# A three-layer feature-crossing kernel: layer 2's products in row tiles of 32, and two transfers routed anew

## The edit

Three things change together.

- Layer 2's products: `x2r` and `blk` hold the samples so that each 32 rows are two samples. One matmul of 128 rows and 320 columns becomes four matmuls of 32 rows and 80 columns, each on its own rows of the array and into its own bank. They come in three bursts per group (6, 6 and 4 sets of four) at slots 28, 68 and 108 rather than one product every fourth slot. A burst uses one bank of the ring, `post_ps`, `a_ps` and `z_ps`; ScalarE copies each bank out once per burst. In the last group the bursts alternate between two sets of four banks, and VectorE does half the copies.
- x2 goes to DRAM in five pieces and comes back as `x2r` in three transfers, where 32 transfers per group went from SBUF to SBUF. `blk` takes 8 transfers rather than 16.
- The rotations are read from `xt` in SBUF, one transfer for each rotation of 39 rows; the store to `xt_rows` is gone. Some slots of layer 0's steps move with this.

```diff
-NARR = 8
+ROWS = 32
+RT = P // ROWS
+PAIR = BLK // RT
+BURSTS = ((0, 6), (6, 12), (12, 16))
+PIECES = ((0, 4), (4, 8), (8, 12), (12, 15), (15, 16))
...
-A_AT = -10
+A_AT = -7
-Z1_AT = [5 + 3 * c for c in range(CHUNKS)]
+Z1_AT = [3 + 3 * c for c in range(CHUNKS)]
...
-P2_SLOT = [27 + 4 * t for t in range(NBLK)]
-S2_SLOT, S2_PER_SLOT = 114, 2
+P2_SLOT = (28, 68, 108)
+S2_SLOT, S2_PER_SLOT = 116, 2
...
-XP_T_SLOT = (93, 99, 158, SLOTS + 2)
+XP_T_SLOT = (93, 103, 158, SLOTS + 36)
+PIECE_SLOT = (54, 94, 134, SLOTS + 3, SLOTS + 11)
...
+        def burst_banks(g, w, s):
+            if g < GROUPS - 1:
+                return u_bank(g + 1, s, w), post_ps, a_ps, z_ps
+            return (post_ps, a_ps, z_ps, x1_ps) if w % 2 else tuple(u_ps)
...
-                for t in range(NBLK):
-                    sp.dma_start(x2r[half * rows:(half + 1) * rows, t, :],
-                                 x2[BLK * t:BLK * (t + 1), half * HALF:(half + 1) * HALF, :]
-                                 ).then_inc(arrived[t * len(arrived) // NBLK], 16)
+                for k in range(slabs_of(c)):
+                    r = RPC * c + k
+                    sp.dma_start(x_rot[F * k:F * (k + 1), c, :], xt[r:r + F, n % 2, :]).then_inc(rot_in[c], 16)
...
+                sp.dma_start(x2_rows[g % 2, :, first:end, :], x2[:, first:end, :]).then_inc(x2_out[k], 16)
+            def fetch_x2(g):
+                for k in range(len(PIECES)):
+                    sp.wait_ge(x2_out[k], 16 * (g + 1))
+                rows = x2_rows[g % 2].rearrange("(t b) d m -> (b d) t m", b=BLK)
+                for w, (t, end) in enumerate(BURSTS):
+                    reach(sp, p2_ready, len(BURSTS) * (g - 1) + w + 1)
+                    sp.dma_start(x2r[:, t:end, :], rows[:, t:end, :]).then_inc(x2r_in[w], 16)
...
-                    pe.matmul(banks[t % len(banks)][:, 0:BLK * FX], x2r[:, t, :], blk[:, t, :],
-                              start=True, stop=True).then_inc(p2_ready, 1)
+                    if g < GROUPS - 1:
+                        bank_is_free(pe, g + 1, s, w)
+                        pe.wait_ge(z_lo_ready, CHUNKS * (QUADS * (g + 1) + w + 1))
+                        pe.wait_ge(xt_copied, min(QUADS * (g + 2) + (-1, 0, 2)[w], ALL_QUADS))
+                        reach(pe, p2_copied, RT * (len(BURSTS) * g + w))
...
+                    t, end = BURSTS[w]
+                    for k in range(end - t):
+                        for r, bank in enumerate(burst_banks(g, w, s)):
+                            rows = slice(ROWS * r, ROWS * (r + 1))
+                            last = pe.matmul(bank[:, PAIR * FX * k:PAIR * FX * (k + 1)], x2r[rows, t + k, :], blk[rows, t + k, :],
+                                             start=True, stop=True)
+                    last.then_inc(p2_ready, 1)
...
-                        act.activation(p2[:, :, BLK * t:BLK * (t + 1)],
-                                       banks[t % len(banks)][:, 0:BLK * FX].rearrange("p (b f) -> p f b", f=FX),
-                                       ACT.Copy).then_inc(p2_copied, 1)
+                for w, slot in enumerate(P2_SLOT):
+                    for r, bank in enumerate(burst_banks(g, w, slot)):
+                        if s == slot + 1 + r and (g < GROUPS - 1 or r % 2 == 0):
+                            act.wait_ge(p2_ready, len(BURSTS) * g + w + 1)
+                            copy_pairs(lambda out, x: act.activation(out, x, ACT.Copy), w, r, bank).then_inc(p2_copied, 1)
...
+            for w, slot in enumerate(P2_SLOT):
+                for r, bank in enumerate(burst_banks(GROUPS - 1, w, slot)):
+                    if r % 2:
+                        dve.wait_ge(p2_ready, len(BURSTS) * (GROUPS - 1) + w + 1)
+                        copy_pairs(dve.tensor_copy, w, r, bank).then_inc(p2_copied_dve, 1)
```

More of the change, by code:

```diff
@@ L35 @@
 ALL_QUADS = GROUPS * QUADS
-HALF = D // 2
 XW = RPC * F + 1
@@ L90 @@
 XP_SLOT = [82 + 4 * q for q in range(QUADS)]
-XP_T_SLOT = (93, 99, 158, SLOTS + 2)
+XP_T_SLOT = (93, 103, 158, SLOTS + 36)
 XT_AFTER = 2
-LAST_HALF_SLOT, Y_SLOT, DENSE_SLOT, HALF_SLOT, BLOCKS_SLOT = 11, 15, 16, 96, 112
+Y_SLOT, DENSE_SLOT, BLOCKS_SLOT = 15, 16, 114
+PIECE_SLOT = (54, 94, 134, SLOTS + 3, SLOTS + 11)
 GATHER_LAST, GATHER_FROM = 7, 10
@@ L144, in build @@
         x2r = sb("x2r", [P, NBLK, M])
-        blk = sb("blk", [P, NBLK, BLK * FX])
+        blk = sb("blk", [P, NBLK, PAIR * FX])
         p2 = sb("p2", [M, FX, P])
@@ L165, in build @@
         w0_twice = nc.dram_tensor("w0_twice", (2, F, 2 * F, M), FP32).ap()
-        xt_rows = nc.dram_tensor("xt_rows", (2 * QUADS, 2 * F, COLS), FP32).ap()
+        x2_rows = nc.dram_tensor("x2_rows", (2, P, D, M), FP32).ap()
         x0_rows = nc.dram_tensor("x0_rows", (P, D, FX), FP32).ap()
@@ L187, in build @@
         rot_in = [sem(f"rot_in{c}") for c in range(CHUNKS)]
-        x2r_in0 = [sem("x2r_in0")]
-        x2r_in1 = [sem(f"x2r_in1_{n}") for n in range(NARR)]
+        x2_out = [sem(f"x2_out{k}") for k in range(len(PIECES))]
+        x2r_in = [sem(f"x2r_in{w}") for w in range(len(BURSTS))]
         y_out = sem("y_out")
@@ L200, in build @@
         xp0_ready = sem("xp0_ready")
-        xt_rows_in = [sem(f"xt_rows_in{k}") for k in range(2)]
         xr_act = sem("xr_act")
@@ L223, in build @@
         p2_copied = sem("p2_copied")
+        p2_copied_dve = sem("p2_copied_dve")
         s2_ready = sem("s2_ready")
@@ L235, in build, with u_bank, bank_is_free, copy_pairs @@
         first_banks = (*u_ps, z_ps)
+        ring = []
+        for abs_slot in range(GROUPS * SLOTS):
+            ring.append((abs_slot, None))
+            if abs_slot >= SLOTS and abs_slot % SLOTS in P2_SLOT:
+                ring.append((abs_slot, P2_SLOT.index(abs_slot % SLOTS)))
+        place = {user: k for k, user in enumerate(ring)}
+        def u_bank(j, s, w=None):
+            return u_ps[place[j * SLOTS + s, w] % RING]
+        def bank_is_free(pe, j, s, w=None):
+            k = place[j * SLOTS + s, w] - RING
+            if k < 0:
+                return
+            slot, pw = ring[k]
+            pj, (pi, pu) = slot // SLOTS, divmod(slot % SLOTS, BANKS)
+            if pw is not None:
+                pe.wait_ge(p2_copied, RT * (len(BURSTS) * (pj - 1) + pw) + 1)
+            elif pu in ACT_BANKS[pi % 2]:
+                pe.wait_ge(act_part, pj * NA + features_before(True, pi, pu + 1))
+            else:
+                pe.wait_ge(dve_part, pj * ND + features_before(False, pi, pu + 1))
+        def burst_banks(g, w, s):
+            if g < GROUPS - 1:
+                return u_bank(g + 1, s, w), post_ps, a_ps, z_ps
+            return (post_ps, a_ps, z_ps, x1_ps) if w % 2 else tuple(u_ps)
+        def copy_pairs(copy, w, r, bank):
+            t, end = BURSTS[w]
+            n = (end - t) * PAIR * FX
+            return copy(p2[:, :, BLK * t:BLK * end].rearrange("g f (t b) -> g t b f", b=BLK)[:, :, PAIR * r:PAIR * (r + 1), :],
+                        bank[:, 0:n].rearrange("g (t b f) -> g t b f", b=PAIR, f=FX))
         block = ctx.enter_context(nc.Block())
@@ L271, in rotations_due @@
                 g, q = divmod(n, QUADS)
-                rows_out = (g - 1) * SLOTS + XP_T_SLOT[q] + XT_AFTER + 1
+                in_xt = (g - 1) * SLOTS + XP_T_SLOT[q] + XT_AFTER + 1
                 for c in range(CHUNKS):
                     product = (n - 2) * QSLOTS + (Z1_AT if n == 2 else Z_AT)[c]
-                    if j * SLOTS + s == max(rows_out, product + 1):
+                    if j * SLOTS + s == max(in_xt, product + 1):
                         yield n, c
@@ L312, in add_up @@
             eng.wait_ge(add_step, done + len(steps))
[L313 to L317, removed]
+            for k, (first, end) in enumerate(PIECES):
+                if i == first:
+                    reach(eng, x2_out[k], 16 * j)
             eng.tensor_tensor(x2[:, i, :], s[:, 0, :], s[:, left, :], ALU.add).then_inc(x2_ready, 1)
@@ L347, in _, with rotate @@
                 sp.dma_start(bt2_sb[:], bt2.rearrange("(k p) -> p k", p=P)).then_inc(mlp_in, 16)
-            def store_xt(n):
+            def rotate(n, c):
                 sp.wait_ge(xt_copied, n + 1)
[L352 to L357, removed]
                 if n > 1:
@@ new lines, in send_x2 @@
+            def send_x2(g, k):
+                first, end = PIECES[k]
+                sp.wait_ge(x2_ready, g * TILES + end)
+                for arrived in x2r_in:
+                    reach(sp, arrived, 16 * (g - 1))
+                sp.dma_start(x2_rows[g % 2, :, first:end, :], x2[:, first:end, :]).then_inc(x2_out[k], 16)
[6 more added lines that the diff above has]
+                    sp.dma_start(x2r[:, t:end, :], rows[:, t:end, :]).then_inc(x2r_in[w], 16)
@@ L372, in blocks @@
             def blocks(g):
                 xp_is_ready(sp, g)
-                reach(sp, blk_in, BLK * 2 * 16 * g)
+                reach(sp, blk_in, BLK * 16 * g)
                 sp.dma_start(x0_rows, xp[:, g % 2, :, XW - FX:XW]).then_inc(x0_rows_in, 16)
```

(64 more changed lines are left out.)

3 lines of the change are left out of this document (removed).

## What the kernel has to compute

```python
x0 = jnp.stack([tbl_f[ids[:, f]] for f in range(39)], axis=1)     # (1024, 39, 16)
xk = x0
for W in (f0, f1, f2):                                            # 39*39, 128*39, 128*39 rows, 128 columns
    z = jnp.einsum('bfd,bgd->bfgd', x0, xk).reshape(b, f * g, d)
    xk = jnp.einsum('bpd,pm->bmd', z, W)
    outs.append(xk)
h = concat([concat(outs, axis=1).sum(axis=-1), dense_ctx], axis=1)
h = relu(h @ W_top1 + b_top1)
h = relu(h @ W_top2 + b_top2)
y = h @ W_top3
```

## The kernel as it stood

| | before |
|---|---|
| time, median of 3 (us) | 1355.34 (1355.29 to 1355.71) |
| the profiled execution's own time / its span (us) | 1356.59 / 1354.8 |
| TensorE matmul busy | 1259.2 us, 93% |
| VectorE busy | 1154.3 us, 85% |
| ScalarE busy | 812.0 us, 60% |
| GpSimd busy | 979.8 us, 72% |
| share of the chain that ended last: TensorE, VectorE, DMA | 76%, 10%, 4% |
| DMA packets, mean rate | 101820, 61 GB/s |

### Its profile

One profiled execution on the slowest core, in us unless ns is written; L12 is line 12 of the kernel. 1 busy time (PEld: TensorE's weight loads), 2 busy tenths in 40 slices (PEclk: granted clock), 3 DMA queues, 4 the chain that ended last, 5 costly groups with the idle time before them and its releaser, 6 DMA issues.

```text
span 1354.8 us, 22347 instructions
## 1 busy us (share of the span) xinstructions
PE 1259.2 (93%) x5973; PEld 1017.0 (75%) x5973; DVE 1154.3 (85%) x3647; ACT 812.0 (60%) x2493; POOL 979.8 (72%) x954
## 2 busy tenths in 40 slices
PE   0399999799999999999999999999999999999987
PEld 0266777578877788777877788777887888788876
DVE  4299999699799997999889897999889998899870
ACT  3155766467466755667566665667556674666542
POOL 7788688677778777886877867886878865465540
PEclk9999999899999999999999999999999999999998
DMA  8322022211222032211222122320322112210101
GB/s 252 82 80 74 17 75 69 72 42 34 75 84 65 15 78 63 80 52 22 75 74 74 29 42 76 83 65 13 78 66 74 49 27 74 80 62 27 31 0 16
DMA packets 101820, 82.78 MB, mean 61 GB/s; under 512 B 45497, under 2 KB 72123, under 8 KB 101617
## 3 DMA queue, kind: packets, MB, share of 16 engines
q1 hardware_dynamic: 90447, 76.23, 19.5%
q0 software_dynamic: 9984, 2.58, 2.5%
q10 hardware_dynamic: 1264, 2.56, 0.6%
HBM read 65.36 MB, written 10.69 MB: 56 GB/s over the span
## 4 chain that ended last, share of the span: by engine, by line
PE 76%; DVE 10%; DMA 4%; issue 3%; POOL 3%; SPq 3%; ACT 1%; DVEq 0%; POOLq 0%
PE u_ps L525 51%; PE x_ps L500 9%; DVE parts L834 6%; PE post_ps L551 5%; PE post_ps L543 4%; POOL xg L430 3%; PE post_ps L560 2%; DVE z_ps L752 2%; DVE z_lo L743 1%; DMA x_rows<-xp 1%; PE post_ps L568 1%; SPq L368 1%; DMA xt_rows<-xt 1%; SPq L363 1%; DMA x2r<-x 1%
## 5 line engine op out<-in xcount | busy, mean ns | idle before, releaser
L834 DVE SCALAR_TENSOR_TENSOR parts<-u_ps,xp,parts 128x128 f32<-128x128 f32 x2816 | 773.6, 340 | 70.4 <-PE u_ps L525 64.7
L310 POOL TENSOR_TENSOR parts<-parts 128x1024 f32<-128x1024 f32 x508 | 621.6, 1224 | 229.4 <-DVE parts L834 131.0
L724 ACT ACTIVATE parts<-u_ps,xp 128x128 f32<-128x128 f32 x1920 | 551.7, 371 | 344.1 <-PE u_ps L525 337.2
L525 PE MATMUL u_ps<-w_hi,x_hi 128*128 128x512 f32 (+1 forms) x1280 | 553.0, 432 | 20.8 <-DVE parts L834 18.1
L525 PE MATMUL u_ps<-w_lo,x_hi 128*128 128x512 f32 (+1 forms) x1280 | 496.4, 388 | 0.0
L525 PE MATMUL u_ps<-w_hi,x_lo 128*128 128x512 f32 (+1 forms) x1280 | 496.3, 388 | 0.0
L430 POOL DMA_INDIRECT xg<-tbl,ids_all x312 | 296.4, 950 | 93.7 <-issue 72.7
L525 PEld LDWEIGHTS u_ps<-w_hi,x_hi 128*128 128x128 f32 x1280 | 241.7, 189 | 110.5 <-DVE parts L834 61.4
L525 PEld LDWEIGHTS u_ps<-w_hi,x_lo 128*128 128x128 f32 x1280 | 240.9, 188 | 48.8
L525 PEld LDWEIGHTS u_ps<-w_lo,x_hi 128*128 128x128 f32 x1280 | 242.5, 189 | 42.3 <-issue 0.2
L658 ACT ACTIVATE z_hi<-z_ps 117x512 fp32r<-117x512 f32 (+1 forms) x217 | 130.9, 603 | 107.8 <-DVE z_ps L752 104.6
(11 more groups left out here) (69 smaller groups left out, 592.5 us busy)
## 6 DMA issues: line engine op xcount, KB each, us to landing
x_rot<-xt_rows SPq DMA_DIRECT2D x186, 234.0 KB
x2r<-x SPq DMA_DIRECT2D x256, 32.0 KB
xg<-tbl,ids_all POOLq DMA_INDIRECT x312
xt_rows<-xt SPq DMA_DIRECT2D x31, 156.0 KB
x_rot<-xt_rows SPq DMA_DIRECT2D x31, 156.0 KB
w_twice<-L_rec_f SPq DMA_DIRECT2D x4, 760.5 KB
x_rows<-xp SPq DMA_DIRECT2D x8, 320.0 KB, 13.2
blk<-x_rows SPq DMA_DIRECT2D x128, 20.0 KB
```

What stands on the lines that cost most here:

```text
L310: eng.tensor_tensor(s[:, to:to + count], s[:, to:to + count], s[:, of:of + count], ALU.add).then_inc(add_step, 1)
L525: last = pe.matmul(out, x1[:, q % 2, r * P:(r + 1) * P], w[:, cols], start=(k == 0), stop=(k == 2))
L724: act.activation(parts[:, i % 2, features_of(True, i, u) + k, :], u_ps[s % RING][:, k * M:(k + 1) * M], ACT.Copy, scale=xp[:, j % 2, i, f: ...
L834: dve.scalar_tensor_tensor(acc, prod, x0, acc, ALU.mult, ALU.add).then_inc(dve_part, 1)
```

## On the chip

The edit cost 0.54% of the run time.

The changed kernel takes 1363.06 us (median of five executions) against 1355.34 us. The ratio is 1.0054, with a 95% interval of 1.0042 to 1.0066: slower by half a per cent. Four of the executions took 1362.88 to 1363.32 us; the fifth took 6644.59 us for a reason that is not known, and the ratio leaves it out.

What follows compares the result with a forecast made beforehand. The prediction took TensorE to bound the kernel where the change acts, with VectorE close behind. From 1355.3 us it subtracted 14 us for the groups and 3 us for the end: 1338 us, 8 times in 10 between 1322 and 1356 us.

Steps and rivals of the forecast that it cites:

- A set of four tiles costs about 0.3 us, and 3.8 us a group become free.: Layer 2's products: four 80-column tiles take 0.3 us against 0.54 us per old product, freeing 3.8 us of TensorE per group.
- Of these, 2 us a group shorten the kernel, because VectorE has 3 us to spare.: Groups with layer 2's products: VectorE's 3 us spare over some 65 us lets 2 us count, seven times, 14 us.
- ScalarE's copies cost part of it.: At the bursts: ScalarE's four copies on end, with the borrowed ring bank, use part of VectorE's 3 us spare.
- Rotations and transfers within the groups were not waited for.: Within the groups: nothing waited for rotations and transfers, so changing them moves nothing.
- The end gains 3 us net.: From x2r's landing to the next step: 11.7 us becomes about 6, less the extra DRAM transfer; net gain 3 us.
- The hop through DRAM: At the end: x2's last piece goes to DRAM and back, one more transfer like the 2.25 us one, 0.64 us issue.
- The named way to a slower kernel, tiles that do not overlap, 0.92 us a set,: Layer 2's small products cost 0.23 us each, 0.38 us more per set, 112 sets: about 1398 us; chance of slower 0.16.

## Review

### Why the prediction was wrong

The prediction was 1338 us, in a range of 1322 to 1356 us, with 0.78 for faster; the kernel took 1363.06 us.

**Main cause.** The kernel became slower because a steady group (one of those in the middle of the run) grew from 155.8 to 158.4 us. In it VectorE has 141 to 142 us of work in every variant, and the group is that plus VectorE's idle time: 13.9 us before, 17.1 us after. That made each steady group 2.6 us longer, and groups 3 to 8 together 12.3 us. The bursts made that idle time: with 13 of a group's 16 sets of four left out of them the group fell back from 158.4 to 155.8 us, while cutting ScalarE's copies to a quarter or less left it at 158.2 us. The starts of the banks show the same by slots: the three stretches of five slots around the bursts took 3.6 us more than before, and the slots from 30 to 94 outside them, from which 14 products with 7.6 us of TensorE's work had gone, only 1.4 us less. Another 0.45 us came from transposes that moved from slot 99 to slot 103, and the later start of the weight products moved 0.9 us from the third quarter to the last, net nothing. That is the whole 2.6 us.

- *A set of four tiles costs about 0.3 us, and 3.8 us a group become free.* Right, rather too careful: 0.22 us a set and 0.25 us a burst, 4.3 us a group instead of 8.6 us, so 4.3 us free.
- *Of these, 2 us a group shorten the kernel, because VectorE has 3 us to spare.* This is the step that failed: instead of 2 us shorter, a steady group became 2.6 us longer. VectorE was rightly seen as close behind, but TensorE, busy for 25.95 of 26 us, was taken for the engine whose time counts, and one discount was put on the difference between removed and added work, though the two stand in different slots. With the old products cut to 80 columns at their old slots, 5.2 us of TensorE's time a group gave 1.8 us. In the bursts, leaving out 2.9 us (13 sets of 0.22 us) gave 2.6 us. So a microsecond of TensorE was worth 0.35 to 0.4 us where the products had been, and 0.9 us where the bursts are. Much of what was freed became idle time of TensorE: 5 us a group rather than 1, in group 6 3.0 us of it waiting for VectorE and 1.6 us for ScalarE to free a bank. A likely reason, which was not isolated: the z products give VectorE 1.4 us each at every fourth slot of a quarter, where it trails TensorE, but none between slots 24 and 35, and there it follows TensorE bank by bank and waits for whatever stands in between. The trace fits this: in slots 0 to 95 of a steady group of the changed kernel VectorE idled 4.3 us behind the two bursts and 0.6 us everywhere else. The bursts have to stand there, since they borrow the banks of the z products.
- *ScalarE's copies cost part of it.* True of 0.2 us a group only. They are slow (1.04 to 1.17 us as the median of a bank, mostly 480 columns; 0.45 us for 320 before) and take 6 us of ScalarE a group that go when they are cut short, but the group got no shorter than that.
- *Slots that moved with the bursts were not priced at all.* Transposes that moved from slot 99 to slot 103 added 0.45 us a group, in the changed kernel and also with the old products put back. The weight products' later start was free of cost. Begun two slots earlier, as before the change, they made the kernel slower still, 1369.42 us; a part of that is TensorE's wait for the last burst's copies.
- *Rotations and transfers within the groups were not waited for.* Wrong, to the advantage of the change. Before it, TensorE waited 9.3 us in the second group for x2's 16 transfers, which were issued from 237.7 us on and over 13.9 us. The profile's page has 15.1 us of idle time in front of the products; two waits make it up, this one and the one at the end. With the new transfers and the old products (and the transposes at slot 21), group 2 took 160.1 us in place of 169.6, and the kernel 1351.63 us, a ratio of 0.9978 (0.9968 to 0.9987). The half of the change that was held to move nothing was the one that paid.
- *The end gains 3 us net.* It lost 2.3 us. The hop through DRAM was priced about right (2.9 us more expected; it took 5.2 us for 3.0). The products took 9.3 us, not 6, and the weight products behind them 11.5 us, not 9.0: TensorE's clock was at half, 1.2 of 2.4 GHz, from 1330 to 1339 us and, as the mean of 0.77 says, for a part of the time to 1351 us. TensorE had stood for 10.6 us before the first product; but with the old products behind the same hop it stood as long, and the weight products took 8.99 us as before. So the idle time alone is not the reason. What differs is what TensorE did after it: small products and a stop for their copies in place of 16 large products. Which of the two kept the clock down was not tested.
- *The named way to a slower kernel, tiles that do not overlap, 0.92 us a set,* did not occur. The Trainium skill, "TensorE: Matmul & The Clock Gate", Part 3 (packing small matmuls), says that tiles on different rows run concurrently and start some 4 ns apart. The trace agrees that they run together; the starts of neighbours are 6 to 7 ns apart in most cases.

### What to carry to other kernels

Where two engines are nearly in balance, the price of work depends on its place. Before moving it, find for each slot which engine waits for which, and use one price for what is removed and another for what is added; freeing the busier engine is worth little by itself: here 5.2 us taken from it at the old slots gave 1.8 us. Work that borrows another stage's buffers can only stand where that stage rests, and that may be just where the second engine has no slack. Look up where each single long wait stands before calling transfers free of cost.

### What the runs showed of the hardware

- fp32 products in row tiles of 32 rows and 80 columns: a pass of four tiles every 0.11 us, as fast as one pass of 128 rows and 80 columns in the old place (0.22 us a product).
- Going from 128 rows to row tiles and back cost about 0.25 us each time: a slot of 0.69 us took 1.39 us with two sets of four tiles and 2.28 us with six, at 0.22 us a set.
- A ScalarE copy of 320 fp32 columns from one bank took 0.45 us when it read with a step of 40 columns and wrote runs of eight side by side, and 0.77 to 0.90 us (medians of the four banks) when it read side by side and wrote each column 512 bytes behind the last. In the second pattern 480 columns took 1.05 to 1.18 us.
